# The product of y with silu(z) moves from VectorE to GpSimd, with a copy of y on ScalarE ahead of it

### What is the reference?

```python
u, z = split(seq @ in_proj_w.T)            # 256 channels each
u = silu(causal_conv4(u) + conv_b)
dt, Bm, Cm = split(u @ x_proj_w.T)         # 8, 16, 16
dt = softplus(dt @ dt_proj_w.T + dt_proj_b)
# per channel d and state n (16 states):
h = exp(dt * A) * h + (dt * u) * Bm        # a scan over the sequence
y = sum_n h[n] * Cm[n] + u * D
y = y * silu(z)
out = y @ out_proj_w.T
```

### Which lines change?

VectorE's `gate_y`, which read `Yt` and z and wrote `yd`, is gone. ScalarE copies the half of y from `Yt` to `yd` (for half 1 in its step 7 of the next chunk, for half 0 in its step 15; its steps run ahead of VectorE's by up to six). GpSimd multiplies `yd` by z in place, after its `hC` product of step 3 of the next chunk (half 1) and of step 11 (half 0). TensorE's first sum of the next half waits for the copy (`b_yc`) where it had waited for the product (`b_yd`); the output product still waits for `b_yd`.

```diff
+            def gate_y(g, k, h):                      # GpSimd
+
+                pool.wait_ge(b_yc, HALF * g + h + 1)
+                pool.wait_ge(f_z, g + 1)
+                pool.tensor_tensor(yd[:, h, :], yd[:, h, :], z[k][:, h, :], ALU.mult).then_inc(b_yd, 1)
...
                         if front and n == 9:
                             low_part(g + 1, 1 - k)
+                        if n == 11:
+                            gate_y(g, k, 0)
+                        if behind and n == 3:
+                            gate_y(g - 1, 1 - k, 1)
                         if front:
                             softplus_tail(n, g + 1, 1 - k)
...
+            gate_y(NCH - 1, 1, 1)
             pool.wait_ge(m_h, NS * NCH)
...
+            def y_half_copy(g, h):                    # ScalarE
+                sc.wait_ge(m_y, NPH * g + (h + 1) * (NPH // 2))
+                after(sc, b_ops, g)
+                nsc.activation(yd[:, h, :], Yt[:, 0:T], ACT.Copy).then_inc(b_yc, 1)
...
                         if front1 and n == 6:
                             front_rsqrt(g + 2)
+                        if behind and n == 7:
+                            y_half_copy(g - 1, 1)
+                        if n == 15:
+                            y_half_copy(g, 0)
                         if late3 and n == 7:
                             rows_copy(g - 3, 1 - k, M1)
                         if front and n == 7:
                             abs_relu(g + 1, 0)
                             exps(g + 1)
...
+            y_half_copy(NCH - 1, 1)
             sc.wait_ge(b_mean, NCH - 1)
...
-            def gate_y(g, r, h):                      # VectorE
-
-                v.wait_ge(m_y, NPH * g + (h + 1) * (NPH // 2))
-                v.wait_ge(f_z, g + 1)
-                after(v, b_ops, g)
-                nv.tensor_tensor(yd[:, h, :], Yt[:, 0:T], z[r][:, h, :], ALU.mult).then_inc(b_yd, 1)
...
-                        if behind and n == 3:
-                            gate_y(g - 1, 1 - k, 1)
-                        if n == 11:
-                            gate_y(g, k, 0)
...
                 if q == 0:                            # TensorE, add_pair
-                    after(pe, b_yd, HALF * g + h)
+                    after(pe, b_yc, HALF * g + h)
                     mm(Yt[:, 0:T], Dg[:, h, :], u[k][:, h, :], start=True, stop=False).then_inc(m_du, 1)
```

More of the change, by code:

```diff
@@ L232, in bass_metaformer_mamba_moe_kernel @@
         m_y = sem("m_y_added")
+        b_yc = sem("b_y_copied")
         b_yd, b_ops, b_x = (sem("b_" + n) for n in "gated out_in_psum residual".split())
@@ L683, in batch @@
                     late = not (first and j < 2)
+                    behind = not (first and j == 0)
                     lb, lj = (b if j >= 2 else b - 1), (j - 2) % JC
@@ L1245, in _ @@
             batches(v, batch)
-            gate_y(NCH - 1, 1, 1)
             back_variance(NCH - 2, M1[:, 0:CP])
```

### What does the profiler show before the change?

How to read it: one execution, slowest core, us unless ns; L and a number is a source line. 1 busy time by engine, 2 the same in 40 slices (tenths; PEclk the granted TensorE clock), 3 DMA queues, 4 the chain that set the end, 5 groups by cost and what they waited for, 6 DMA issues and landing times.

```text
span 2422.5 us, 29914 instructions
## 1 busy us (share of the span) xinstructions
PE 2125.9 (88%) x8076; PEld 1139.4 (47%) x8077; DVE 1304.1 (54%) x2069; ACT 1024.6 (42%) x2069; POOL 1217.9 (50%) x1133
## 2 busy tenths in 40 slices
PE   3676778889988989888977959999999999999995
PEld 3232335455545555545545734444444444444443
DVE  2399999998989989999893301111111111111112
ACT  2668877777667777777742101111110111011100
POOL 1498998888978889888772521111111111111110
PEclk7578789999989999999988989999999999999996
DMA  3456555555655545554545331312214404131116
GB/s 127 130 139 177 137 143 145 145 132 135 154 131 142 143 127 153 142 151 130 139 112 192 105 118 19 129 26 71 76 26 130 130 17 130 26 127 20 26 22 165
DMA packets 158600, 271.83 MB, mean 112 GB/s; under 512 B 18496, under 2 KB 105640, under 8 KB 155904
## 3 DMA queue, kind: packets, MB, share of 16 engines
q1 hardware_dynamic: 147264, 247.65, 35.9%
q0 software_dynamic: 11200, 22.63, 5.2%
HBM read 222.63 MB, written 51.79 MB: 113 GB/s over the span
## 4 chain that ended last, share of the span: by engine, by line
PE 50%; DVE 16%; issue 12%; ACT 10%; DMA 6%; POOL 5%; SPq 1%; DVEq 0%; POOLq 0%; ACTq 0%
PE pair L1784 21%; PE single L1796 12%; DVE WALL L1242 11%; PE pair L1541 5%; DMA u<-xrows,gix 3%; PE pair L1547 2%; ACT WALL L960 2%; POOL slots L727 2%; POOL WALL L692 2%; DVE pair L1221 1%; PE pair L1633 1%; ACT L785 1%; PE single L1459 1%; PE single L1496 1%; DVE pair L1219 1%
## 5 line engine op out<-in xcount | busy, mean ns | idle before, releaser
L692 POOL TENSOR_TENSOR WALL<-WALL 128x768 f32<-128x768 f32 x384 | 693.9, 1812 | 76.3 <-DVE WALL L1242 59.1
L1242 DVE TENSOR_TENSOR_SCAN WALL<-WALL,carry,pair 128x384 f32<-128x384 f32 x640 | 610.2, 993 | 0.0
L1784 PE MATMUL pair<-WALL,zz 128*128 x1376 | 599.3, 593 | 1.9 <-ACT zz L1055 1.0
L960 ACT ACTIVATE WALL<-WALL,AnR 128x384 f32<-128x384 f32 x768 | 425.3, 605 | 55.3 <-DVE WALL L1242 44.4
L760 POOL DMA_INDIRECT yrows<-sp,aix x43 | 68.2, 1586 | 690.6 <-ACT sp L1067 638.2
L1784 PEld LDWEIGHTS pair<-WALL,zz 128*128 128x128 f32 x1376 | 258.7, 191 | 311.7 <-issue 311.7
L1371 DVE SCALAR_TENSOR_TENSOR sp<-XA,tab,pair 128x512 f32<-128x512 f32 x86 | 64.3, 748 | 591.5 <-ACT XA L1061 591.5
L1541 PE MATMUL pair<-XA,WALL 128*128 128x288 f32 x1024 | 297.9, 442 | 47.9 <-ACT XA L888 40.1
L1796 PE MATMUL single<-WALL,sp 128*128 x688 | 303.1, 593 | 2.7 <-issue 1.5
L1061 ACT ACTIVATE XA<-pair 128x512 f32<-128x512 f32 x86 | 51.3, 597 | 578.9 <-PE pair L1784 578.9
L1541 PEld LDWEIGHTS pair<-XA,WALL 128*128 128x128 f32 x1024 | 207.1, 207 | 128.7 <-issue 42.3
(11 more groups left out here) (247 smaller groups left out, 2236.6 us busy)
## 6 DMA issues: line engine op xcount, KB each, us to landing
WALL<-dtd SPq DMA_DIRECT2D x384, 192.0 KB, 3.9
WALL<-in_L_ffn_w_dram SPq DMA_DIRECT2D x24, 2048.0 KB, 13.8
WALL<-wsd SPq DMA_DIRECT2D x144, 256.0 KB, 3.1
WALL<-crows SPq DMA_DIRECT2D x96, 192.0 KB, 4.1
dtd<-sp SPq DMA_DIRECT2D x96, 192.0 KB, 2.8
WALL<-wsd SPq DMA_DIRECT2D x16, 768.0 KB, 4.8
X<-in_x_dram SPq DMA_DIRECT2D x4, 1152.0 KB, 6.6
xrows<-rows SPq DMA_DIRECT2D x24, 192.0 KB, 2.8
```

The source lines that it names most:

```text
L692: pool.tensor_tensor(hC[m], hs[:, (NS * j + n) % HRING, :, :], Cs[k][:, n % NPH // 2, :].unsqueeze(1).to_broadcast([P, HALF, T]), ALU.mult ...
L960: a = nsc.activation(dA[(NS * j + n) % AHEAD][:, e, :], dtR[:, h * NQ + c + e, :], ACT.Exp, scale=AnR[:, c + e, h, q:q + 1])
L1242: scan = nv.tensor_tensor_scan(hs[:, m, e, :], dA[(NS * j + n) % AHEAD][:, e, :], dBu[e], init, ALU.mult, ALU.add)
L1784: last = mm(bank[2 * w + q][:, :], xT[k][:, r, :], WALL[:, ds(off + (w * RR * I + r * I + q * 512), 512)], start=(r == 0), stop=(r == RR - 1))
```

### How long did it take before?

| what | value |
|---|---|
| median of 3 runs | 2426.9 us (2424.86 to 2427.22) |
| the profiled execution | 2424.27 us, span 2422.5 us |
| granted TensorE clock, mean | 0.923 |
| PE busy | 2125.9 us, 88% |
| VectorE (DVE) busy | 1304.1 us, 54% |
| GpSimd (POOL) busy | 1217.9 us, 50% |
| ScalarE (ACT) busy | 1024.6 us, 42% |
| 1300 to 1380 us: PE, DVE, POOL busy | 72.56, 32.30, 24.55 us |
| 1380 to 2422 us: PE, DVE, POOL busy | 985.34, 133.93, 150.03 us |

### What happened to the run time?

Change in run time: -0.98%.

The changed kernel takes 2403.45 us (median of 4 runs, 2402.63 to 2404.29) against 2427.06 us before (4 runs, 2424.86 to 2429.51): 23.6 us less, a ratio of 0.9902 with a 95% interval of 0.9885 to 0.9920. The two profiled executions took 2424.27 and 2404.29 us, spans of 2422.5 and 2402.6 us.

A forecast was written before the change was run, and what follows sets the result against it. VectorE was taken to bound the chunks; 26.4 us of products and half of 21.6 us of waits made 37 us off, less 16 us given back for GpSimd: 21 us less, 2406 us, between 2386 and 2430.

The forecast's parts named there:

- VectorE bounds the chunks: While the 24 chunks run, VectorE sets the time: busy 140.05 of 150 us from 700 to 850 us, its scans never waiting.
- The 48 products come off whole, 26.4 us: Two products a chunk leave VectorE, 550 ns each; all 26.4 us were counted as gain.
- VectorE stands 21.6 us ahead of the 48 products, and half of it goes, 10.8 us: VectorE's wait for TensorE's sums, 16.2 us before 36 products, scaled to 21.6 us for 48; half counted as gain.
- A third of GpSimd's 48 us is given back, 16 us: GpSimd's 48 new products of about 1000 ns cost 16 us of the gain, through TensorE's later spreads of B.
- The earlier release of the bank spares TensorE a little: The bank of y comes free by ScalarE's copy instead of busy VectorE's product, sparing TensorE a little; no size given.
- GpSimd's lag sets the rate: Strongest opposing case: two GpSimd products lengthen each chunk almost whole, all 48 us given back against 37 gained, 2438 us; slower: 0.17.

### Why was the prediction right?

The change took 23.6 us off a kernel of 2427 us (ratio 0.9902, 0.9885 to 0.9920), against 21 us forecast. The main cause is that VectorE, which sets the pace of the chunks, lost two things from its own order: an instruction that takes 0.47 us of it twice a chunk (the load), and a wait for TensorE's sums in front of it. With a product of the same length, whose result nobody reads, put back on VectorE the changed kernel took 2417.2 us, so the load is worth some 14 us (17 by the ratios) once the wait is gone. With that product also waiting for TensorE's sums it took 2426.6 us, the time of before, so the wait is worth 8 to 9 us. Nothing measurable is left for the rest of the change. The profiled executions divide it more evenly, 11.5 us for the load and 11.1 for the wait, so the split is known to some 5 us only; the sum is firm.

- **VectorE bounds the chunks.** Right. From the first product by B to the last scan the stretch became 21.3 us shorter and VectorE's busy time 21.0 us.
- **The 48 products come off whole, 26.4 us.** Too large. They were counted by their duration of 550 ns, but the next instruction starts 0.47 us after one, which makes 22 us for the 47 inside the stretch. And part of that time is needed anyway: sooner at its later places, VectorE waits there for TensorE. Putting the load back cost about 14 to 17 us: VectorE was busy 21.5 us longer and stood 10.0 us less. With the wait still in place, cutting the product from 384 to 8 columns in the kernel before gave just 7.3 us.
- **VectorE stands 21.6 us ahead of the 48 products, and half of it goes, 10.8 us.** The size fits, the reading does not. The 16.2 us seen between 400 and 1300 us were scaled up from 36 products to 48, but the other 12 waited nowhere: all 48 stood 16.2 us in 7 places, 3.8 us of it behind the last scan and 12.4 us in the chunks. Taking the wait alone out of the kernel with the load gave 9.4 us (8.3 by the ratios), so most of the 12.4 us came off, not half of 21.6. In the change as a whole the wait at the product vanished, and others (for B, for the shared expert's sums, for the variance) grew by 9.4 us; VectorE's time not busy stayed at 55.7 and 55.4 us.
- **A third of GpSimd's 48 us is given back, 16 us.** This step failed. With GpSimd's product left out the changed kernel took 2405.9 us, no less than with it, and the stretch of the chunks was 1156.7 us long against 1156.9. GpSimd's product fell into time in which it stood idle: its wait ahead of softplus was 29.8 us without the product and 10.0 us with it, as the forecast had it possible for a part. TensorE's weight loads did wait 9.4 us longer for GpSimd with it (71.8 us against 62.4), but that did not reach the end. The slice from 700 to 850 us, in which GpSimd was put at about 134.3 us busy (six products of 1 us on 128.6 make 134.6), had 138.8.
- **The earlier release of the bank spares TensorE a little.** Nothing that shows: TensorE had stood only 2.5 us for VectorE's reading of the bank, and with load and wait back and the early release kept, the ratio to before was 1.0005 (0.9996 to 1.0015).

So the closeness of the sum is luck. The load and the wait together were put at 37 us off and gave 21 us (15 to 26 by the interval) with GpSimd's product left out; the 16 us too much were taken away again by 16 us for a GpSimd cost that was not there. The fear that GpSimd's lag sets the rate was not borne out at this load, but it was near: a second set of 48 products on GpSimd cost 10.6 us of its 48 us, with GpSimd busy 94% of the stretch.

What the runs leave open: the worth of load and wait depends on the order in which they are taken away (7.3 us for most of the load with the wait there, 14 to 17 without it). That GpSimd's product costs nothing was measured in the changed kernel alone, and which of TensorE's stretches made VectorE's other waits longer was not tried. Nor was the release of the bank tried by itself, without the copy and GpSimd's product.

### What carries over to other kernels?

Count an instruction on the pacing engine by the distance to the start of the next one, and its wait as a second term, since taking out only the load can leave the engine standing longer at its other waits. Do not scale a wait up by the number of instructions: look at where it stands. Here 7 of 48 places held all of it. Work moved to GpSimd cost nothing here, where it fell into a wait of GpSimd's, and as much again cost 10.6 us; price the idle time at the place of the move, and not by the engine's busy share. When work is split between a copy and a product, look at where the operands of what stays on VectorE come from before putting it next to a busy GpSimd.

### What did the runs show of the hardware?

- A VectorE product of 128x384 with one operand in a bank took 548 ns in the median and at most 558, with GpSimd busy 86% of the stretch of the chunks. With both operands in memory (the copy kept on ScalarE, the product put back on VectorE) it took 1474 ns in the median, from 539 to 3835 ns, and the kernel 2466.7 us, 40 us more than before. VectorE stood through up to three GpSimd instructions in a row, not one: a product that began at 788.00 us ended 0.42 us after the last of three ended at 791.41. By "Who interferes with whom" in "SBUF — State Buffer" of the Trainium skill the two share a pair of ports by an exclusive lock. The trace agrees, but the lock is told there as held for the whole instruction, and here three passed. It goes the other way too: beside a VectorE product of 0.54 us a GpSimd instruction that took at most 392 ns before the change took 0.90 us.
- The other side of it: after the change GpSimd's product reads both its operands from memory next to VectorE's scans and products, each of which reads one operand from a bank, and neither shows a price. It takes 997 ns, and VectorE's products by B took 534 ns in the median against 538 before.
- Successive VectorE instructions overlap in the records: a product of 540 ns is followed by the next start after 0.47 us. The duration goes with the columns only in part: 548 ns for 384 of them, 157 ns for 8.
